# A two-layer decoder on eight cores: the retention stage projects the raw stream, and the layer norm's deviations enter later

## The chip, the cores and the metric

One Trainium2 chip; the kernel runs on 8 cores at once, two for each of the four batch elements, and each core stores 128 of its element's 256 rows. The cores do not exchange data. The metric is the device time of the slowest core in microseconds; lower is better. Engines: PE (TensorE), DVE (VectorE), ACT (ScalarE), POOL (GpSimd), SP (issues the transfers).

## The reference

```python
x = x + L0_attn(layernorm(x))      # stage A: windowed attention
x = x + L0_xattn(layernorm(x), ctx)  # stage B: cross attention, 8 heads
x = x + L0_ffn(layernorm(x))       # stage C: 16 experts, top 2, and a shared one
x = x + L1_attn(layernorm(x))      # stage D: retention, 16 heads of 8, below
x = x + L1_xattn(layernorm(x), ctx)  # stage E: cross attention, 16 heads
x = x + L1_ffn(layernorm(x))       # stage F: 8 experts, top 2

def layernorm(x): return (x - mean(x)) / sqrt(var(x) + 1e-5)

def L1_attn(x):                    # (4, 256, 128)
    Q, K, V = (einsum('bld,hde->bhle', x, W) for W in (Wq, Wk, Wv))
    scores = einsum('bhle,bhme->bhlm', Q, K) * decay[h, l, m] / sqrt(8)   # gamma_h ** (l - m), 0 for m > l
    out = einsum('bhlm,bhme->bhle', scores, V)
    # group norm of each head over its 8 features and all 256 rows, weight and bias
    return groupnorm(out) @ Wout
```

## The kernel before, in words

Every core computes its batch element's full 256 rows through stages A to D, in two tiles of 128 rows (`NT` = 2), and its own 128 rows in E and F. All operands stay on the chip; all matrices are float32. The order of the work is written by hand in one list, `PLAN`: each entry is "stage.step", and each engine walks the list and carries out the steps that its own table of functions knows, in that order. Engines meet only at counting semaphores: `due(name, stage, k)` is the count a wait needs. An entry `X.busy.b.n` puts n idle products (128x512, bf16, of zeros) into PE's queue with bank b of PSUM as the target; nothing reads them.

Stage D before, step by step. `sum`: DVE adds the experts' result to the stream, tile by tile, into `xs`. `busy`: eight idle products. `stats`, `aggr`: DVE's mean and variance of each row. `root`: POOL raises variance + eps to the power −0.5 into `rstd`, one instruction for each tile. `xn`: DVE subtracts the mean and multiplies by `rstd`. `turn`: PE transposes; `xnT` (ACT, tile 0) and `xnT1` (DVE, tile 1) copy the transposed tiles from PSUM. `qkv`: PE multiplies by the weights: turned keys to bank 6, turned queries to bank 5, natural keys of tile 0 to bank 4, values to bank 7. `lift` (five steps, DVE): keys with their decay (`kTd`), queries of tile 0 and 1 spread over four heads with their decay (`qTd`), natural keys with decay (`kd`), queries of tile 1 with decay (`st_q`). `vp`, `vs`: ACT copies tile 0's values, and all values into their places in `vd`. `s1`: PE's scores, tile 0 to banks 0 to 3, then tile 1 to banks 4 to 7. `sm`: ACT copies the first quarter of the scores ("unit" 0) to SBUF, and `sm0`: POOL multiplies it by the causal pattern. `mask`: DVE masks units 1, 2, 3 straight from PSUM. `st`, `stA`, `ub`: the state that tile 0 hands to tile 1: PE's product of `kd` and `vp`, ACT's copy, POOL's product with the heads' blocks. `o`: PE's products of masked scores and values in the order of units 1, 2, 0, then the state times `st_q`, then unit 3. The group norm and the output projection follow, and stage E.

Of the kernel before, what the change touches and what calls it, by code (L numbers as in the profile page):

```python
# [16 lines left out]
P = 128  # L17
# [27 lines left out]
       ("d_gqb", 512), ("d_gq", 128), ("d_gkT", 128), ("d_gk", 128), ("d_gblk", 128), ("d_avg", 128), ("causal", 128)]  # L45
# [20 lines left out]
for names, per in [  # L66
        ("xt0 xnT0", dict.fromkeys("ABCDEF", 1)),
        ("ve rs", {"A": 2, "B": 2, "C": 2, "D": 2, "E": 1, "F": 1}),
        ("xn", {"A": 2, "B": 2, "C": 2, "D": 2, "E": 1}),
# [59 lines left out]
for name in """  # L129
# [12 lines left out]
    D.owno D.av D.busy.3.4 D.gv D.gv D.gv D.gr D.gv D.norm D.yi D.y E.busy.3.8 E.stats E.aggr E.root E.xn E.rb E.cen E.cen E.cen
    E.cen E.cen E.cen E.turn E.xnT E.q E.busy.3.2 E.qzA E.qzA E.s1 E.s1 E.mx E.s1 E.mx E.busy.3.2 E.cl E.mt E.busy.4.3 E.qdA E.s2
    E.mx E.p E.mx E.cl E.mt E.busy.1.2 E.qdV E.s2 E.p E.pc E.den E.p E.pv E.pc E.den E.pv E.p E.pc E.den E.pv E.pc E.den E.pv E.on
    E.on E.yi E.busy.4.1 E.y F.stats F.aggr F.root F.xnT F.lg F.gu F.gu F.route F.route F.pick F.pick F.nml F.pl F.pick F.pick
    F.weigh F.weigh F.gw F.gw F.tu F.th F.gw F.gw F.tu F.busy.6.11 F.h F.th F.ht F.h F.ht F.z F.hT F.z F.out F.hT
# [16 lines left out]
def bass_decoder_kernel(nc, x, ctxT, rows, wctx, packs, out):  # L163
    with ExitStack() as ctx:
# [192 lines left out]
        def _(pool):  # L357
# [91 lines left out]
            def group_root(stage, k):  # L449
# [5 lines left out]
                    "cw3": weight_parts, "sm0": causal_first, ("D", "ub"): retention_state, "gr": group_root,  # L455
# [5 lines left out]
        def _(pe):  # L461
            mm, tr = nc.tensor.matmul, nc.tensor.transpose

            def turn(stage, k):
# [339 lines left out]
            def head_average(stage, k):  # L804
# [9 lines left out]
                    ("A", "o"): window_values, ("D", "qkv"): retention_project, ("D", "o"): retention_values}  # L814
# [4 lines left out]
        def _(act):  # L819
# [579 lines left out]
```

## Time and profile before

| | us |
|---|---|
| three runs | 95.51, 97.05, 95.65; median 95.65 |
| the profiled execution | 95.47 |
| its span, first to last instruction, slowest core | 93.6 |
| spans of the eight cores | 93.0 to 93.6 |
| granted TensorE clock | 0.999 to 1.000 on all cores |

The profiled execution is one run with the profiler on; its span is about 1.9 us shorter than its time, which also holds what lies before the first and after the last instruction. Times in the rows count from the start of the span. The length of one PE instruction contains its way through the array, so instructions queued behind each other overlap: the distance between starts is the cost of one in a queue.

### The profile page before, as it was taken

Reading aid. Unit: us, or ns where it says so; the run is one execution under the profiler, and the core shown is the slowest. Engines: PE = TensorE matmul, PEld = TensorE weight load, DVE = VectorE, ACT = ScalarE, POOL = GpSimd, SP = SyncE. Lnnn points to the kernel's source line nnn. Section 1 sums busy time; section 2 is a strip of 40 time slices with the busy share of each in tenths; the row PEclk is TensorE's granted clock in tenths of the full one; section 3 lists DMA queues with packets and bytes.
Section 4 is the critical chain, followed back from the end, with each engine's and each line's share of the span. In section 5 each row is a group of like instructions: output and inputs, shape, how many; then the busy total and the mean of one; then the engine's idle time right before and its main releaser. Section 6 shows DMA issues by size and latency. Waiting matters only on the chain.

```text
span 93.6 us, 1946 instructions; the slowest of 8 cores (93.0 to 93.6 us)
## 1 busy us (share of the span) xinstructions
PE 81.3 (87%) x755; PEld 53.4 (57%) x755; DVE 59.6 (64%) x177; ACT 27.9 (30%) x69; POOL 19.0 (20%) x43
## 2 busy tenths in 40 slices
PE   4999998688879969999999689996897889989880
PEld 1348884465668538976887272554351448767250
DVE  1433836549577855978966668975629965558820
ACT  5114664200479023424110116100120368111330
POOL 7800206970000220130000401802200000002600
PEclk9999999999999999999999999999999999999999
DMA  1979999920000000000000000000000000000000
GB/s 46 216 224 304 326 312 304 349 101 4 0 0 7 0 0 0 0 7 0 0 0 0 0 0 4 7 0 0 0 0 0 4 0 0 7 0 0 0 7 28
DMA packets 1673, 5.28 MB, mean 56 GB/s; under 512 B 320, under 2 KB 928, under 8 KB 1536
## 3 DMA queue, kind: packets, MB, share of 16 engines
q1 hardware_dynamic: 1664, 5.15, 18.1%
q8 instruction: 6, 0.10, 0.5%
q14 instruction: 3, 0.02, 0.1%
HBM read 5.09 MB, written 0.07 MB: 55 GB/s over the span
## 4 chain that ended last, share of the span: by engine, by line
PE 62%; DVE 18%; ACT 7%; issue 5%; POOL 4%; DVEq 0%; POOLq 0%
PE ps L475 10%; PE ps L689 9%; PE ps L726 5%; PE ps L589 5%; POOL rstd L399 3%; PE ps L573 3%; PE ps L535 2%; PE ps L538 2%; PE ps L576 2%; PE ps L797 2%; ACT pT L868 2%; DVE rden L1083 2%; PE ps L468 2%; PE ps L635 2%; PE ps L548 1%
## 5 line engine op out<-in xcount | busy, mean ns | idle before, releaser
L475 PE MATMUL ps<-idle_in 128*128 128x512 bf16 x77 | 22.5, 416 | 1.2 <-DVE idle_in L1292 1.2
L399 POOL TENSOR_TENSOR rstd<-mv,neghalf 128x1 f32<-128x1 f32 x10 | 5.4, 551 | 47.0 <-DVE mv L982 46.9
L475 PEld LDWEIGHTS ps<-idle_in 128*128 128x128 bf16 x77 | 7.7, 106 | 8.9 <-issue 3.1
L689 PE MATMUL ps<-xnT,pack 128*128 128x256 f32 x36 | 9.0, 387 | 0.0
L868 ACT ACTIVATE pT<-ps 128x1024 f32<-128x1024 f32 x8 | 7.8, 1022 | 3.5 <-PE ps L573 1.9
L825 ACT COPY xnT<-ps 128x128 f32<-128x128 f32 x6 | 1.6, 265 | 19.5 <-PE ps L468 15.7
L689 PEld LDWEIGHTS ps<-xnT,pack 128*128 128x128 f32 x36 | 6.5, 190 | 1.2 <-issue 0.2
L887 ACT ACTIVATE th<-ps 128x256 f32<-128x256 f32 x9 | 3.5, 383 | 9.6 <-PE ps L689 9.1
L1059 DVE TENSOR_REDUCE shift_E<-ps 128x4 f32<-128x1024 f32 x4 | 4.7, 1221 | 2.0 <-PE ps L538 2.0
L1059 DVE TENSOR_REDUCE shift_B<-ps 128x4 f32<-128x1024 f32 x4 | 4.6, 1219 | 1.5 <-PE ps L535 1.5
L726 PE MATMUL ps<-pack,hT 128*128 128x128 f32 x36 | 5.1, 283 | 0.0
L726 PEld LDWEIGHTS ps<-pack,hT 128*128 128x128 f32 x36 | 4.7, 191 | 0.6 <-issue 0.2
L1142 DVE SCALAR_TENSOR_TENSOR ga<-th,ps 128x256 f32<-128x256 f32 x9 | 3.7, 416 | 2.0 <-ACT th L887 2.0
L535 PE MATMUL ps<-kC_B,qC_B 32*128 32x256 f32 x32 | 3.1, 393 | 0.9 <-DVE shift_B L1059 0.6
L1147 DVE SCALAR_TENSOR_TENSOR hT<-ga,ps 128x256 f32<-128x256 f32 x9 | 3.8, 418 | 0.1
L976 DVE BATCH_NORM_STATS2 stats<-ps 128x6 f32<-128x128 f32 x6 | 1.7, 297 | 3.2 <-PE ps L635 3.1
L468 PE MATMUL ps<-first,xn 128*128 128x128 f32 x9 | 3.1, 343 | 0.8 <-DVE xn L986 0.7
L413 POOL TENSOR_SCALAR kE<-kC_E,pack 128x256 f32<-128x256 f32 x4 | 3.6, 924 | 0.4 <-ACT kC_E L843 0.4
L1229 DVE TENSOR_TENSOR scm<-ps,pack 128x1024 f32<-128x1024 f32 x3 | 3.5, 1219 | 0.4 <-PE ps L775 0.4
L538 PE MATMUL ps<-kE,qC_E 32*128 32x512 f32 x16 | 3.1, 624 | 0.6 <-DVE shift_E L1059 0.6
L1071 DVE TENSOR_SCALAR pT<-pT 128x1024 f32<-128x1024 f32 x4 | 2.8, 694 | 1.3 <-ACT pT L868 1.2
L1159 DVE TENSOR_TENSOR hT<-hT,ps 128x256 f32<-128x256 f32 x8 | 3.3, 418 | 0.5 <-PE ps L714 0.4
(195 smaller groups left out, 146.1 us busy)
## 6 DMA issues: line engine op xcount, KB each, us to landing
pack<-pack_dram SPq DMA_DIRECT2D x1, 1736.0 KB, 11.8
pack<-pack_dram SPq DMA_DIRECT2D x1, 897.0 KB, 14.2
pack<-pack_dram SPq DMA_DIRECT2D x1, 772.0 KB, 15.0
pack<-pack_dram SPq DMA_DIRECT2D x2, 192.0 KB, 10.2
rows_sb<-rows_dram SPq DMA_DIRECT2D x1, 320.0 KB, 6.1
wctx_sb<-wctx_dram SPq DMA_DIRECT2D x1, 288.0 KB, 5.4
pack<-pack_dram SPq DMA_DIRECT2D x1, 257.5 KB, 3.0
first<-x_dram SPq DMA_DIRECT2D x1, 192.0 KB, 2.4
```

The costliest lines, as they stand in the source:

```text
L399: G.tensor_tensor(rstd[:, k:k + 1], mv[:, k, 1:2], neghalf[:, 0:1], ALU.pow).then_inc(sem("rs"), 1)
L468: tr(ps[:, T_BANK[stage][k], 0:P], xn[:, k, :], ident).then_inc(sem(f"xt{k}"), 1)
L475: mm(ps[:, bank, :], idle_in[:, 0:P], idle_in[:, :], start=True, stop=True)
L535: last = mm(ps[:, S1_BANK["B"][r][g], T * SEQ:(T + 1) * SEQ], qC["B"][row_tile(g), T, r * P:(r + 1) * P], kC["B"][row_tile(g), T, :], star ...
L538: last = mm(ps[:, S1_BANK["E"][r][g], :], qC["E"][row_tile(g), r, :], kE[row_tile(g), r].rearrange("p a n -> p (a n)"), start=True, stop=True)
L589: last = mm(ps[32 * c:32 * c + 32, banks[stage][k // pairs], 0:P], lhs(HEADS[stage] // QUADS * c + slot, slot, t), p, start=(k % pairs == ...
L689: last = mm(ps[:, k % 4, n * SEQ:(n + 1) * SEQ], lhs, xnT[:, :], start=True, stop=True)
L726: last = mm(ps[:, 7, t * DM:(t + 1) * DM], hT[:, k, t * P:(t + 1) * P], w, start=(k == 0 and t == 0), stop=(k == BLOCKS), skip_group_check ...
L868: A(pT[:, 2 * k:2 * k + 2, :], two_banks(*S2_BANK[stage][k]), ACT.Exp, scale=(DM // HEADS[stage]) ** -0.5).then_inc(sem("p"), 1)
L1059: V.tensor_reduce(o, scores, AX.X, ALU.max, negate=True).then_inc(sem("mx"), 1)
L1142: V.scalar_tensor_tensor(ga[:, k % 2], th[:, k % 3], 1.0, ps[:, k % 4, 0:SEQ], ALU.add, ALU.mult).then_inc(sem("ga"), 1)
L1147: V.scalar_tensor_tensor(hT[:, k], ga[:, k % 2], 0.5, ps[:, k % 4, SEQ:2 * SEQ], ALU.mult, ALU.mult).then_inc(sem("h"), 1)
```

## The change

Layer norm is linear but for the reciprocal deviation r of each row: norm(x) W = r (x C) W, with C = I − 1/128 (the centring matrix), and C can be multiplied into W. The change uses that for stage D.

- `wc`, `wD`: PE multiplies the three weight matrices (384 columns) by `cen` into bank 6, ahead of stage C's idle products, which drop from seven to four and move to bank 7; ACT copies the result to `wD` behind stage C's first tanh. `cen` adds 128 columns to the weight pack of stage D.
- `turn` transposes the raw stream `xs` as soon as each tile is summed; the eight idle products ahead of it become one. Both copies of the transposed tiles are on ACT (`xnTb`). DVE's `xn` of stage D is gone; its statistics follow behind.
- r of the key rows and the query rows must now enter the scores and the state. `rq`: DVE squares `rstd`. `rbp`: two PE products spread `rstd` over all partitions, turned, beside the natural keys in bank 4. `mk`: DVE builds for each tile a mask, causal pattern times r of the query times r squared of the key (the second r belongs to the value), which takes the place of the causal pattern in `sm0` and `mask`. `vp` on ACT gets r squared as its scale. `rbc`: ACT copies tile 1's spread deviations to `rb`, and `qr`: POOL multiplies the queries in `st_q` by them.
- The values' projection becomes a step of its own (`dv`) behind `rbp`. The second scores, which overwrite bank 4, also wait for `rb`.

The diff, cut to its core ("..." stands for lines left out; the plan's other lines are only re-wrapped):

```diff
-       ("d_gqb", 512), ("d_gq", 128), ("d_gkT", 128), ("d_gk", 128), ("d_gblk", 128), ("d_avg", 128), ("causal", 128)]
+       ("d_gqb", 512), ("d_gq", 128), ("d_gkT", 128), ("d_gk", 128), ("d_gblk", 128), ("d_avg", 128), ("causal", 128), ("cen", 128)]
...
-        ("xn", {"A": 2, "B": 2, "C": 2, "D": 2, "E": 1}),
+        ("xn", {"A": 2, "B": 2, "C": 2, "E": 1}),
...
+        ("wd wD rbp mk rb qr", {"D": 1}),
...
-    B.ks B.on B.p B.on B.pv B.den B.den B.pv B.on B.clear B.yi B.yi B.y B.on C.stats B.sel C.aggr B.y C.busy.6.7 C.root C.stats
-    C.aggr C.root C.xn C.xn C.turn C.xs C.xnT C.xs C.turn C.xnT1 C.lg C.route C.gu C.th C.gu C.busy.5.2 C.route C.pl C.gu C.th C.ga
...
-    C.gu C.z C.ga C.th C.cb C.cwh C.z C.h C.cwh C.z C.ga C.cwh C.h C.z C.cwh C.z C.sum C.sum D.busy.1.8 D.stats D.aggr D.stats
-    D.root D.aggr D.root D.xn D.xn D.turn D.xnT D.turn D.xnT1 D.qkv D.lift D.lift D.vp D.lift D.vs D.lift D.s1 D.lift D.s1 D.sm D.st
-    D.stA D.sm0 D.ub D.mask D.mask D.mask D.ownx D.ownx D.o D.busy.3.2 D.o D.o D.o D.st2 D.o D.busy.3.3 D.st2 D.st2 D.st2 D.owno
...
+    B.ks B.on B.p B.on B.pv B.den B.den B.pv B.on B.clear B.yi B.yi B.y B.on C.stats B.sel C.aggr B.y D.wc C.busy.7.4 C.root C.stats
+    C.aggr C.root C.xn C.xn C.turn C.xs C.xnT C.xs C.turn C.xnT1 C.lg C.route C.gu C.th D.wD C.gu C.busy.5.2 C.route C.pl C.gu C.th
...
+    C.cwh C.gu C.z C.ga C.th C.cb C.cwh C.z C.h C.cwh C.z C.ga C.cwh C.h C.z C.cwh C.z C.sum C.sum D.busy.1.1 D.turn D.xnT D.turn
+    D.xnTb D.stats D.aggr D.stats D.root D.aggr D.root D.qkv D.lift D.rq D.lift D.lift D.rbp D.dv D.vp D.mk D.mk D.vs D.lift D.rbc
+    D.lift D.s1 D.s1 D.qr D.sm D.st D.stA D.sm0 D.ub D.mask D.mask D.mask D.ownx D.ownx D.o D.busy.3.2 D.o D.o D.o D.st2 D.o
...
+        wD = sb("wD", [P, 3, DM])
+        rsq = sb("rsq", [P, NT])
+        maskr = sb("maskr", [P, NT, P])
+        rb = sb("rb", [P, P])
...
             def causal_first(stage, k):
...
+                pool.wait_ge(sem("mk"), due("mk", "D"))
...
-                G.tensor_tensor(v, v, W["causal"].unsqueeze(1).unsqueeze(1).to_broadcast([P, 2, QUADS, P]),
+                G.tensor_tensor(v, v, maskr[:, 0].unsqueeze(1).unsqueeze(1).to_broadcast([P, 2, QUADS, P]),
...
+            def queries_deviation(stage, k):
+                pool.wait_ge(sem("qn"), due("qn", "D"))
+                pool.wait_ge(sem("rb"), due("rb", "D"))
+                G.tensor_tensor(st_q[:, P:2 * P], st_q[:, P:2 * P], rb[:, :], ALU.mult).then_inc(sem("qr"), 1)
             def gate_times_up(stage, k):
...
             def turn(stage, k):
+                if stage == "D":
+                    pe.wait_ge(sem("x"), due("x", "C", k + 1))
+                    tr(ps[:, T_BANK["D"][k], 0:P], xs[:, k, :], ident).then_inc(sem(f"xt{k}"), 1)
+                    return
...
+                    pe.wait_ge(sem("wD"), due("wD", "D"))
...
+            def centre_weights(stage, k):
+                pe.wait_ge(sem("pack4_in"), 16)
+                mm(ps[:, 6, 0:3 * DM], W["cen"], pack_sb[4][:, 0:3 * DM], start=True, stop=True).then_inc(sem("wd"), 1)
             def retention_project(stage, k):
-                pe.wait_ge(sem("pack4_in"), 16)
+                pe.wait_ge(sem("wD"), due("wD", "D"))
...
-                mm(ps[:, 6, 0:SEQ], W["d_wk"], xnT[:, :], start=True, stop=True).then_inc(sem("q"), 1)
-                mm(ps[:, 5, 0:SEQ], W["d_wq"], xnT[:, :], start=True, stop=True).then_inc(sem("q"), 1)
-                mm(ps[:, 4, 0:P], xnT[:, 0:P], W["d_wk"], start=True, stop=True)
+                mm(ps[:, 6, 0:SEQ], wD[:, 1], xnT[:, :], start=True, stop=True).then_inc(sem("q"), 1)
+                mm(ps[:, 5, 0:SEQ], wD[:, 0], xnT[:, :], start=True, stop=True).then_inc(sem("q"), 1)
+                mm(ps[:, 4, 0:P], xnT[:, 0:P], wD[:, 1], start=True, stop=False, skip_group_check=True)
+            def spread_deviation(stage, k):
+                pe.wait_ge(sem("rs"), due("rs", "D"))
+                for c in range(NT):
+                    last = mm(ps[:, 4, (c + 1) * P:(c + 2) * P], rstd[:, c:c + 1].to_broadcast([P, P]), ident,
+                              start=False, stop=(c == NT - 1), skip_group_check=True)
+                last.then_inc(sem("rbp"), 1)
+            def retention_values_project(stage, k):
...
-                    last = mm(ps[:, 7, t * P:(t + 1) * P], xnT[:, t * P:(t + 1) * P], W["d_wv"], start=True, stop=True)
+                    last = mm(ps[:, 7, t * P:(t + 1) * P], xnT[:, t * P:(t + 1) * P], wD[:, 2], start=True, stop=True)
...
             def retention_state(stage, k):
...
+                    pe.wait_ge(sem("rb"), due("rb", "D"))
...
-                    pe.wait_ge(sem("qn"), due("qn", "D"))
+                    pe.wait_ge(sem("qr"), due("qr", "D"))
...
+            def second_turn_copy(stage, k):
+                act.wait_ge(sem("xt1"), due("xt1", "D"))
+                copy(xnT[:, P:2 * P], ps[:, T_BANK["D"][1], 0:P]).then_inc(sem("xnT1"), 1)
+            def centred_weights(stage, k):
+                act.wait_ge(sem("wd"), due("wd", "D"))
+                copy(wD[:, :, :].rearrange("p n d -> p (n d)"), ps[:, 6, 0:3 * DM]).then_inc(sem("wD"), 1)
+            def deviation_copy(stage, k):
+                act.wait_ge(sem("rbp"), due("rbp", "D"))
+                act.wait_ge(sem("mk"), due("mk", "D"))
+                act.wait_ge(sem("kn"), due("kn", "D"))
+                copy(rb[:, :], ps[:, 4, 2 * P:3 * P]).then_inc(sem("rb"), 1)
             def first_values(stage, k):
...
-                copy(vp[:, :], ps[:, 7, 0:P]).then_inc(sem("vp"), 1)
+                act.wait_ge(sem("rq"), 1)
+                A(vp[:, :], ps[:, 7, 0:P], ACT.Identity, scale=rsq[:, 0:1]).then_inc(sem("vp"), 1)
             def state_copy(stage, k):
...
-                    dve.wait_ge(sem("v"), due("v", "D"))
+                    dve.wait_ge(sem("rbp"), due("rbp", "D"))
...
+            def deviation_square(stage, k):
+                dve.wait_ge(sem("rs"), due("rs", "D"))
+                V.tensor_tensor(rsq[:, :], rstd[:, :], rstd[:, :], ALU.mult).then_inc(sem("rq"), 1)
+            def causal_deviation(stage, k):
+                if k == 0:
+                    dve.wait_ge(sem("rq"), 1)
+                    dve.wait_ge(sem("rbp"), due("rbp", "D"))
+                last = V.scalar_tensor_tensor(maskr[:, k], ps[:, 4, (k + 1) * P:(k + 2) * P], rsq[:, k:k + 1], W["causal"], ALU.mult, ALU.mult)
+                if k == NT - 1:
+                    last.then_inc(sem("mk"), 1)
             def causal(stage, k):
...
+                if k == 0:
+                    dve.wait_ge(sem("mk"), due("mk", "D"))
...
-                                W["causal"].unsqueeze(1).unsqueeze(1).to_broadcast([P, 2, QUADS, P]), ALU.mult).then_inc(sem("mx"), 1)
+                                maskr[:, n // 2].unsqueeze(1).unsqueeze(1).to_broadcast([P, 2, QUADS, P]), ALU.mult).then_inc(sem("mx"), 1)
             def own_stream(stage, k):
...
+        "cen": np.eye(P) - 1.0 / DM,
...
```

## Rows read from the trace of the kernel before

**Rows 1.** The page: the chain that ended last by engine.
```profile
PE 62%; DVE 18%; ACT 7%; issue 5%; POOL 4%; DVEq 0%; POOLq 0%
```

**Rows 2.** Chain of waits in time order, stage D: start us, length us, what.
```profile
53.93 0.69 PE ps L751 x2
...
55.91 1.18 PE ps L775 x8
57.10 1.02 ACT scm L941
...
60.89 0.42 PE ps L785 x2
61.31 0.62 PE ps L797 x16
```

**Rows 3.** Timeline, stage D: start us, length us, engine, line, operation, count, [idle before].
```profile
50.61 0.49 DVE L1165 TENSOR_TENSOR xs<-ps,xs 128x128 f32<-128x128 f32 x2 [0.80 <-PE ps L726]
...
51.62 1.07 POOL L399 TENSOR_TENSOR rstd<-mv,neghalf 128x1 f32<-128x1 f32 x2 [10.94 <-DVE mv L982]
...
52.61 0.33 PE L468 MATMUL ps<-first,xn 128*128 128x128 f32 x1 [0.31 <-DVE xn L986]
...
52.97 0.27 ACT L825 COPY xnT<-ps 128x128 f32<-128x128 f32 x1 [4.82 <-PE ps L468]
...
53.49 0.29 DVE L991 COPY xnT<-ps 128x128 f32<-128x128 f32 x1 [0.42 <-PE ps L468]
...
54.71 0.42 DVE L1212 TENSOR_TENSOR kTd<-ps,pack 128x256 f32<-128x256 f32 x1 [0.93 <-PE ps L751]
54.87 0.39 PE L753 MATMUL ps<-pack,xnT 128*128 128x128 f32 x2
...
55.07 0.69 DVE L1217 TENSOR_TENSOR qTd<-ps,pack 128x512 f32<-128x512 f32 x1
...
55.09 0.61 PE L755 MATMUL ps<-pack,xnT 128*128 128x128 f32 x4
55.73 0.27 ACT L932 COPY vp<-ps 128x128 f32<-128x128 f32 x1 [2.50 <-PE ps L755]
...
56.11 0.56 ACT L925 COPY vd<-ps 128x64 f32<-128x64 f32 x4
...
56.47 0.28 DVE L1223 TENSOR_TENSOR st_q<-ps,pack 128x128 f32<-128x128 f32 x1
56.93 0.34 PEld L775 LDWEIGHTS ps<-qTd,kTd 32*128 32x128 f32 x8 [0.71 <-issue]
...
57.10 3.49 DVE L1229 TENSOR_TENSOR scm<-ps,pack 128x1024 f32<-128x1024 f32 x3 [0.35 <-PE ps L775]
58.19 2.00 POOL L441 TENSOR_TENSOR scm<-scm,pack 128x1024 f32<-128x1024 f32 x1 [5.50 <-ACT scm L941]
...
60.15 0.41 POOL L435 TENSOR_TENSOR ub<-st_q,pack 128x128 f32<-128x128 f32 x1
```

**Rows 4.** Groups by line: busy us, mean ns; a scale, a lane operand.
```profile
L1247 DVE SCALAR_TENSOR_TENSOR osel<-ps,pack,osel 128x128 f32<-128x128 f32 x1 | 0.4, 351 | 0.0
...
L860 ACT ACTIVATE qS_B<-ps,pack 128x128 f32<-128x128 f32 x2 | 0.6, 364 | 5.2 <-PE ps L548 5.2
```

**Rows 5.** Timeline of stage C's start, and the group of a 384-column copy.
```profile
32.12 1.67 PE L475 MATMUL ps<-idle_in 128*128 128x512 bf16 x7
...
37.40 0.38 ACT L887 ACTIVATE th<-ps 128x256 f32<-128x256 f32 x1
...
38.44 0.16 DVE L1129 RECIPROCAL rsl<-sml 128x2 f32<-128x2 f32 x1
...
L904 ACT COPY vA<-ps 128x384 f32<-128x384 f32 x1 | 0.5, 479 | 0.1
```

**Rows 6.** Chain of waits at the start; stretch: PE, PEld, DVE, ACT, POOL busy, clock.
```profile
1.19 4.02 PE ps L475 x9
...
51.00:54.00 3.00, 2.02 (x10) 0.77 (x7) 1.85 (x8) 0.27 (x1) 1.07 (x2) 1.00 0.00 0
```

More of the change, by code:

```diff
@@ L134 @@
     B.mx E.kx B.s1 B.mx B.mt B.busy.6.2 B.qdA B.mx B.s2 B.p B.mx B.mt B.busy.4.1 B.qdV B.p B.s2 B.ks B.ks B.pv B.pv B.den B.den B.p
-    B.ks B.on B.p B.on B.pv B.den B.den B.pv B.on B.clear B.yi B.yi B.y B.on C.stats B.sel C.aggr B.y C.busy.6.7 C.root C.stats
-    C.aggr C.root C.xn C.xn C.turn C.xs C.xnT C.xs C.turn C.xnT1 C.lg C.route C.gu C.th C.gu C.busy.5.2 C.route C.pl C.gu C.th C.ga
-    C.pick C.h C.pick C.pick C.weigh C.gu C.z C.th C.ga C.weigh C.h C.busy.5.2 C.gu C.cw3 C.cw3 C.cw3 C.cw3 C.cw3 C.th C.ga C.h C.gu
@@ L138 @@
-    C.th C.ga C.h C.th C.cwt C.cwT C.ga C.h C.gu C.cb C.cb C.ga C.h C.th C.gu C.cwh C.cwh C.z C.z C.cb C.ga C.th C.cwh C.z C.h C.cwh
-    C.gu C.z C.ga C.th C.cb C.cwh C.z C.h C.cwh C.z C.ga C.cwh C.h C.z C.cwh C.z C.sum C.sum D.busy.1.8 D.stats D.aggr D.stats
-    D.root D.aggr D.root D.xn D.xn D.turn D.xnT D.turn D.xnT1 D.qkv D.lift D.lift D.vp D.lift D.vs D.lift D.s1 D.lift D.s1 D.sm D.st
-    D.stA D.sm0 D.ub D.mask D.mask D.mask D.ownx D.ownx D.o D.busy.3.2 D.o D.o D.o D.st2 D.o D.busy.3.3 D.st2 D.st2 D.st2 D.owno
@@ L142 @@
[L142 to L145, printed above, removed]
@@ L146 @@
-    F.weigh F.weigh F.gw F.gw F.tu F.th F.gw F.gw F.tu F.busy.6.11 F.h F.th F.ht F.h F.ht F.z F.hT F.z F.out F.hT
+    B.ks B.on B.p B.on B.pv B.den B.den B.pv B.on B.clear B.yi B.yi B.y B.on C.stats B.sel C.aggr B.y D.wc C.busy.7.4 C.root C.stats
+    C.aggr C.root C.xn C.xn C.turn C.xs C.xnT C.xs C.turn C.xnT1 C.lg C.route C.gu C.th D.wD C.gu C.busy.5.2 C.route C.pl C.gu C.th
+    C.ga C.pick C.h C.pick C.pick C.weigh C.gu C.z C.th C.ga C.weigh C.h C.busy.5.2 C.gu C.cw3 C.cw3 C.cw3 C.cw3 C.cw3 C.th C.ga C.h
@@ new lines @@
+    C.gu C.th C.ga C.h C.th C.cwt C.cwT C.ga C.h C.gu C.cb C.cb C.ga C.h C.th C.gu C.cwh C.cwh C.z C.z C.cb C.ga C.th C.cwh C.z C.h
+    C.cwh C.gu C.z C.ga C.th C.cb C.cwh C.z C.h C.cwh C.z C.ga C.cwh C.h C.z C.cwh C.z C.sum C.sum D.busy.1.1 D.turn D.xnT D.turn
+    D.xnTb D.stats D.aggr D.stats D.root D.aggr D.root D.qkv D.lift D.rq D.lift D.lift D.rbp D.dv D.vp D.mk D.mk D.vs D.lift D.rbc
+    D.lift D.s1 D.s1 D.qr D.sm D.st D.stA D.sm0 D.ub D.mask D.mask D.mask D.ownx D.ownx D.o D.busy.3.2 D.o D.o D.o D.st2 D.o
@@ new lines @@
+    D.busy.3.3 D.st2 D.st2 D.st2 D.owno D.owno D.av D.busy.3.4 D.gv D.gv D.gv D.gr D.gv D.norm D.yi D.y E.busy.3.8 E.stats E.aggr
+    E.root E.xn E.rb E.cen E.cen E.cen E.cen E.cen E.cen E.turn E.xnT E.q E.busy.3.2 E.qzA E.qzA E.s1 E.s1 E.mx E.s1 E.mx E.busy.3.2
+    E.cl E.mt E.busy.4.3 E.qdA E.s2 E.mx E.p E.mx E.cl E.mt E.busy.1.2 E.qdV E.s2 E.p E.pc E.den E.p E.pv E.pc E.den E.pv E.p E.pc
+    E.den E.pv E.pc E.den E.pv E.on E.on E.yi E.busy.4.1 E.y F.stats F.aggr F.root F.xnT F.lg F.gu F.gu F.route F.route F.pick
@@ L147 @@
+    F.pick F.nml F.pl F.pick F.pick F.weigh F.weigh F.gw F.gw F.tu F.th F.gw F.gw F.tu F.busy.6.11 F.h F.th F.ht F.h F.ht F.z F.hT
+    F.z F.out F.hT
 """.split():
@@ L454, in _ @@
             todo = {"clear": clear_step, "root": root, "bias": residual_bias, "kx": keys_apart,
-                    "cw3": weight_parts, "sm0": causal_first, ("D", "ub"): retention_state, "gr": group_root,
+                    "cw3": weight_parts, "sm0": causal_first, ("D", "ub"): retention_state, ("D", "qr"): queries_deviation, "gr": group_root,
                     "tu": gate_times_up}
@@ L813, in _ @@
                     ("A", "qkv"): window_project, ("A", "scores"): window_scores, ("A", "turn_p"): window_turn,
-                    ("A", "o"): window_values, ("D", "qkv"): retention_project, ("D", "o"): retention_values}
+                    ("A", "o"): window_values, ("D", "qkv"): retention_project, ("D", "wc"): centre_weights, ("D", "rbp"): spread_deviation, ("D", "dv"): retention_values_project, ("D", "o"): retention_values}
             for do, stage, k in order(todo):
@@ L941, in first_scores @@
                 copy(unit_scores(0), unit_banks(0)).then_inc(sem("p"), 1)
-            todo = {("C", "xs"): stream_copy, "xnT": turn_copy, ("B", "kz"): keys_copy, ("E", "kz"): keys_copy, "qzA": queries_copy, "qdA": queries_shifted, "sel": selectors, "p": exponentials, "pl": router_exp, "th": gate_tanh,
+            todo = {("C", "xs"): stream_copy, ("D", "xnTb"): second_turn_copy, ("D", "wD"): centred_weights, ("D", "rbc"): deviation_copy, "xnT": turn_copy, ("B", "kz"): keys_copy, ("E", "kz"): keys_copy, "qzA": queries_copy, "qdA": queries_shifted, "sel": selectors, "p": exponentials, "pl": router_exp, "th": gate_tanh,
                     "cwT": weights_copy, "hT": hidden_copy, ("A", "kz"): window_lift, ("A", "vs"): window_values_copy,
@@ L1288, in _ @@
                     ("A", "qz"): window_queries, ("A", "max"): window_max, ("A", "share"): window_share,
-                    ("D", "lift"): retention_lift,
+                    ("D", "lift"): retention_lift, ("D", "rq"): deviation_square, ("D", "mk"): causal_deviation,
                     ("D", "mask"): causal, ("D", "ownx"): own_stream, ("D", "owno"): own_output,
```

## Prediction

> **What bounds the kernel now.** I read the page first: the chain that ended last lies 62% on TensorE (PE), 18% on VectorE (DVE), and the rest on ScalarE (ACT), GpSimd (POOL) and issue [rows 1]. The kernel is one dependent chain through six stages; what counts is which links of stage D the change takes out and what then comes last. The chain of waits of stage D shows that [rows 2], and the timeline of the same stretch gives each instruction its time [rows 3].
>
> The chain enters stage D when the second half of the stream is summed (50.61 + 0.49 = 51.10 us) [rows 3]. From there to the first projection at 53.93 it runs through the normalisation: statistics, the two powers on POOL until 52.69, DVE's scaled copies, a transpose, and the copy of its result. Then come projection, DVE's lifts of keys and queries, the first scores at 55.91, their masking, the values' products. The last batch of values starts at 61.31, behind the state's product (60.89) [rows 2], which waited for POOL: POOL masks one quarter of the scores in 2.00 us (58.19 to 60.19) and then the state in 0.41 us [rows 3]. DVE's three masks end at 57.10 + 3.49 = 60.59, so DVE has about 0.6 us to spare at the last batch. Two limits thus follow each other: the front (until the first scores), then ACT's copy, POOL's mask, POOL's state.
>
> **The front, removed and moved.** The transposes of D no longer wait for statistics. The second half is in place at 51.10, and PE, with seven of the eight idle products gone, takes it at about 51.2 (links between engines in these rows cost 0.03 to 0.15 us). Before, the first transpose started at 52.61 and ACT's copy of it at 52.97, 0.36 us later [rows 3]. Now ACT makes both copies: the first at about 51.3, the second when it is turned (51.2 + 0.36) and ACT is free (51.3 + 0.27), so at about 51.6, done at 51.86. With the 0.14 us that lay between DVE's copy and the projection before (53.49 + 0.29 to 53.93) [rows 2, 3], the projection starts at 52.0: **1.9 us earlier**. The second POOL power still ends at 52.69, since DVE's statistics keep their place and only its two scaled copies go.
>
> **What then comes late.** All times follow the start Q = 52.0.
>
> PE: keys, queries and the natural keys take 55.09 − 53.93 = 1.16 us until the values' products begin [rows 3]. The two products that spread the deviation are put ahead of these; the nearest rows are the values' own, two products (four instructions) in 0.61 with the tail of the last, some 0.22 each in the queue. So 0.44 us more, and PE is through with the values, too, at 52.0 + 1.16 + 0.44 + 0.44 = 54.04. The powers (52.69) are there when PE reaches the spread at 53.2.
>
> DVE: the keys' lift started 0.78 us after the projection (54.71 − 53.93), now 52.78; the square of the deviations (two numbers per lane) costs a start of some 0.1; the first queries' lift starts 0.36 after the keys' before and 0.46 now, 53.24, and is done after 0.69 us at 53.9. The first scores, which began 0.15 after it (55.76 to 55.91), could start at 54.05: PE and DVE arrive together, 1.85 us earlier. Of the spread's 0.44 us only what exceeds DVE is paid, here next to nothing.
>
> The second scores overwrite banks 4 to 7, among them the spread deviations. Before, they followed the first without a gap, at 56.93. Now they wait for a new chain. On DVE, the product of the late queries started 1.40 us after the first queries' lift (56.47 − 55.07) [rows 3], behind the second queries' lift and the natural keys. Two masks now stand between, each 0.35 us alone by a row with two tensors and a scalar [rows 4]; queued instructions overlap by nearly 0.1 (the second queries' lift in 1.40 − 0.69), so 0.27 each. The late queries thus start at 53.24 + 1.40 + 0.54 = 55.18 and end at 55.46; the natural keys are done some 0.2 before, 55.26. ACT: the values arrive at 55.73 − 53.93 + 0.44 after Q, 54.24. Their first copy now reads a scale per lane: 0.36 instead of 0.27 us [rows 4]. The four copies of the other values started 0.38 after it; with 0.1 more they run from 54.7 to 55.3. Then the deviation's copy, 0.27 us, also held by DVE's natural keys (55.26): 55.35 to 55.62. So the second scores start at about 55.7, **1.25 us earlier** than before instead of 1.85, and ACT's copy of the first scores, queued behind the deviation's copy, at about 55.65 instead of 57.10: **1.45 us earlier**. Who waits for it: POOL. Its new product of queries and deviation (0.41 us by the state's row) fits between 55.7 and 56.1, before the scores' copy is done (1.09 us from its start to POOL's, 57.10 to 58.19 [rows 2, 3]), so it costs nothing; without that cover it would cost its 0.41. Then the mask 56.75 to 58.75 and the state until 59.1. PE's third batch, state product and last batch follow as before, the last at 59.8 to 59.9 against 61.31.
>
> DVE's masks: the first at 55.4; the second needs the second scores, which take as long as the first (1.18 [rows 2]), 56.9; two masks take 3.49 × 2/3 = 2.33, so the third ends at 59.25, before 60.59. PE wants it at 59.8, so DVE is again some 0.5 us early. **The sum for stage D is 1.9 − 0.05 (first scores) − 0.4 (ACT's copy behind the scaled copy and the deviation's copy) = 1.45 us.**
>
> **Stage C's share.** The centring product has 384 columns; two products of 256 took 54.87 − 53.93 = 0.94 us [rows 2, 3], so 0.70 for it. It takes the place of three of seven idle products (seven took 1.67 us, 0.24 each with the tail, 0.72 for three) [rows 5]. Net nothing; −0.1 to +0.1 by the rounding of both. Its copy on ACT is priced by a row of the same shape, 0.48 us [rows 5]. It goes ahead of the router's exponentials and the second tanh, which then starts at about 37.9 instead of 37.40. DVE takes up the router's result with the reciprocal at 38.44, 0.5 us after the exponentials would now end, and the gate right behind it: hidden. Without this cover it would cost its 0.48. The extra 128 columns of the weight pack are a transfer that nothing waits for at 32 us: on the path of stage C's start stand only PE, DVE and POOL.
>
> **Bounds of what the trace does not show.** The spread loads weights from one column repeated 128 times. Low end: nothing, since PE and DVE arrive together. High end: each as dear as a 256-column product, 0.47, which shifts the first scores, values and ACT's chain by about 0.4. I take 0.22, because size and passes are those of that row. The deviation's copy: low end nothing (if it starts before the first scores are done, ACT's chain is 0.35 earlier); high end 0.36 plus a wait of 0.1. The masks: as long as the keys' lift (0.42 each [rows 3]) they add 0.15 to the second scores, whose masks have 0.5 to spare; as short as a copy (0.27) they save as little.
>
> **Rivals.** (1) *The front's gain arrives whole.* If the deviation's copy gets ahead of the first scores, 1.9 us are kept: 95.47 − 1.9 = 93.6. For it: ACT idles until 54.24. Against it: the copy needs DVE's natural keys, the sixth DVE step after Q, and the plan puts four value copies ahead. (2) *The new wait eats more.* Spread at its high end and stage C's copy uncovered: 1.45 − 0.4 − 0.48 = 0.6, so 94.9. Against it: the nearest rows have the same shape. (3) *TensorE's clock falls*, the case that ends slower than before. Seven idle products (1.67 us) leave the front, so PE now has a thin stretch from 50.6 to 52.0 with 0.55 us of transposes. At the kernel's start nine idle products took 4.02 us, 0.45 each, the level of 1.2 GHz; in the body seven took 1.67, the level of 2.4 GHz [rows 5, 6]. If the level fell in the thin stretch, PE's part of the 8.0 us from projection to last batch (53.93 to 61.93), at PE's 62% of the chain [rows 1, 2] 5.0 us, would double at most; if the level came back after 4 us of slow work as at the start, half of it, 2.5. The middle gives 95.47 − 1.45 + 3.75 = 97.8. Against it: the stretch from 51 to 54 was only 2.02 of 3.00 us busy and kept a granted clock of 1.00 [rows 6]; the same stretch moved ahead is about 2.1 of 3 us busy in the new order, since projection and spread close up. It decides only if the new 50.6 to 52.0 counts as idle.
>
> The Trainium skill, "TensorE: Matmul & The Clock Gate", Part 1 (the HAM clock gate), has the throttled state as the default and activity as what releases it. By that rule removing idle products speaks for rival 3; this trace's 67% busy stretch that kept its level speaks against. By the rule the time would be the rival's, by the row the forecast's.
>
> **How the numbers follow.** The profiled execution took 95.47 us for a span of 93.6; the runs' median is 95.65, 0.18 more. The forecast is 95.47 − 1.45 = 94.0 on the first basis, 94.2 on the second; I give 94.1. Chances: forecast 0.70, rival 1 0.14, rival 2 0.10, rival 3 0.06. A change of 2% (1.9 us, below 93.7) is about what this measurement can tell from none. Faster by over 2%: rival 1 and the forecast's edge, 0.19. Slower by over 2%: rival 3, 0.06. Within: 0.75. The range runs from rival 1 with 0.2 us of scatter, 93.4, to rival 2 with the same, 95.1; it leaves out rival 3 and edges.
>
> **What would show it.** In the new profile: first projection near 52.0; first scores near 54.1 and behind it a gap of about 0.6 us before the second scores (55.7), which before had none; ACT's copy of the scores near 55.6; DVE's masks from 55.4 with a short wait before the second; the values' last batch near 59.8; everything from stage E on shifted alike, and stage C's end unchanged at 50.6. I am wrong if idle products in D or E take 0.45 instead of 0.24 us, if the end of stage C moves, or if the second scores follow the first without a gap.

## The result, and the profile after

The changed kernel took **94.67 us** in the median of 20 runs (94.39 to 95.48), the kernel before, on the same chip, 95.87 in the median of as many. Some runs of a kernel fall into a slower state (here one of 104.22 us before), and ratios leave those out. The ratio is 0.989, 95% interval 0.9873 to 0.9908: about 1.05 us less, which is real and under 2%. The forecast was 94.1 with a range from 93.4 to 95.1, "within 2%" the likeliest.

The profiled execution of the changed kernel took 94.39 us for a span of 92.4 on its slowest core, core 5; before it was 95.47 for 93.6. The page's head, its part 4, and one group of its part 5 (busy us, mean ns of one, idle time before):

```profile
span 92.4 us, 1948 instructions; the slowest of 8 cores (91.5 to 92.4 us)
...
PE 54%; DVE 22%; ACT 7%; issue 6%; POOL 4%; DMA 3%; DVEq 0%; ACTq 0%; POOLq 0%
...
L1295 DVE TENSOR_TENSOR scm<-ps,maskr 128x1024 f32<-128x1024 f32 x3 | 3.6, 1222 | 0.5 <-PE ps L809 0.5
```

TensorE's share of the chain fell and VectorE's rose against [rows 1]. That comparison says little of the gain, since the chain can follow another of two nearly equal paths; the stage itself has to be read. The chain of waits of stage D after, which answers to [rows 2] (start us, length us, what):

```profile
51.59 0.27 ACT xnT L859
51.85 0.21 ACT xnT L965
...
52.20 0.69 PE ps L774 x2
...
52.97 0.42 DVE kTd L1262
...
53.47 0.56 DVE qTd L1267
...
54.58 0.60 DVE maskr L1285 x2
55.18 0.21 DVE kd L1271
...
55.49 0.28 ACT rb L976
55.77 0.35 issue
56.12 1.14 PE ps L809 x8
57.26 0.42 PE ps L795 x2
57.67 0.57 PE ps L831 x16
58.25 0.54 PE ps L492 x2
58.79 1.03 PE ps L831 x32
59.82 0.42 PE ps L819 x2
60.24 0.62 PE ps L831 x16
```

The timeline of the same stretch has what the chain leaves out; it answers to [rows 3]:

```profile
50.88 0.49 DVE L1215 TENSOR_TENSOR xs<-ps,xs 128x128 f32<-128x128 f32 x2 [0.80 <-PE ps L744]
...
53.80 0.61 PE L788 MATMUL ps<-wD,xnT 128*128 128x128 f32 x4
...
54.34 1.14 PE L809 MATMUL ps<-qTd,kTd 32*128 32x512 f32 x8
...
55.65 1.02 ACT L991 COPY scm<-ps 128x1024 f32<-128x1024 f32 x1
55.90 0.46 POOL L455 TENSOR_TENSOR st_q<-st_q,rb 128x128 f32<-128x128 f32 x1 [2.94 <-ACT rb L976]
...
56.75 2.37 POOL L448 TENSOR_TENSOR scm<-scm,maskr 128x1024 f32<-128x1024 f32 x1 [0.40 <-ACT scm L991]
...
57.31 2.36 DVE L1295 TENSOR_TENSOR scm<-ps,maskr 128x1024 f32<-128x1024 f32 x2 [0.47 <-PE ps L809]
...
58.72 0.83 PEld L831 LDWEIGHTS ps<-scm,vd 128*32 128x32 f32 x32 [0.42 <-DVE scm L1295]
...
59.08 0.41 POOL L441 TENSOR_TENSOR ub<-st_q,pack 128x128 f32<-128x128 f32 x1
```

How to compare the two: the start of stage D, where the second half of the stream is summed, is at 51.10 us before [rows 3] and at 50.88 + 0.49 = 51.37 here. This offset comes from ahead of stage B, where the same core differs by some tenths from execution to execution, so every time has to be taken from that point. So taken, the first projection comes at 0.83 us (2.83 before), the first scores at 2.97 (4.81), the values' last batch at 60.24 − 51.37 = 8.87 (10.21). The idle 0.47 us in front of VectorE's second mask is the new wait. The line at 58.72 shows TensorE's weight load (PEld) for the second batch of values, released by that mask.

Measured in the same way on each of the 8 cores, from the end of the stream's sum to the start of the last statistics of the group norm, **stage D took 10.85 us before and 9.52 after, on every core within 0.02: 1.33 us less.** From the start of B to that sum both kernels take 37.37 (37.35 to 37.42), and from D's end to the end of the span 31.3 or 31.4 on average, 31.2 to 31.7 by core. Thus stage C's centring product and copy cost nothing. The answer to [rows 5], the timeline at the start of stage C and at its gates:

```profile
32.42 0.81 PE L769 MATMUL ps<-pack 128*128 128x384 f32 x2
...
33.07 1.03 PE L492 MATMUL ps<-idle_in 128*128 128x512 bf16 x4
...
37.08 0.47 ACT L969 COPY wD<-ps 128x384 f32<-128x384 f32 x1
...
37.95 0.40 ACT L921 ACTIVATE th<-ps 128x256 f32<-128x256 f32 x1
```

Of the stage's 1.33 us the ratio shows 1.05 (0.88 to 1.21). Over the runs of after_again and of the kernel before beside it (below), the mean of the cores' spans fell by 1.14 us (93.25 to 92.11) and the slowest core's by 1.06 (93.69 to 92.63); the time outside the span is 0.1 longer. In the one profiled execution of each, the mean span fell by 1.29.

### The profile page after: what moved, and what is told of

It is laid out like the page before. It is cut to its first block, busy times and chain, and to the rows that moved or that the text cites. A ratio compares the mean times of both kernels' runs of the same rounds, so it can differ in the third digit from the quotient of the medians.

```text
span 92.4 us, 1948 instructions; the slowest of 8 cores (91.5 to 92.4 us)
## 1 busy us (share of the span) xinstructions
PE 79.7 (86%) x751; PEld 52.4 (57%) x751; DVE 59.6 (65%) x177; ACT 28.7 (31%) x72; POOL 19.9 (22%) x44
## 4 chain that ended last, share of the span: by engine, by line
PE 54%; DVE 22%; ACT 7%; issue 6%; POOL 4%; DMA 3%; DVEq 0%; ACTq 0%; POOLq 0%
PE ps L706 9%; PE ps L492 5%; PE ps L744 5%; PE ps L606 4%; DMA first<-x_dram 3%; DVE rden L1133 3%; PE ps L590 3%; PE ps L552 3%; PE ps L593 2%; PE ps L555 2%; PE ps L831 2%; POOL rstd L405 2%; ACT pT L902 2%; PE ps L485 2%; PE ps L652 2%
## 5 line engine op out<-in xcount | busy, mean ns | idle before, releaser
L492 PE MATMUL ps<-idle_in 128*128 128x512 bf16 x67 | 19.8, 413 | 1.2 <-DVE idle_in L1358 1.2
L492 PEld LDWEIGHTS ps<-idle_in 128*128 128x128 bf16 x67 | 6.7, 107 | 8.0 <-issue 3.3
L1295 DVE TENSOR_TENSOR scm<-ps,maskr 128x1024 f32<-128x1024 f32 x3 | 3.6, 1222 | 0.5 <-PE ps L809 0.5
L1133 DVE RECIPROCAL rden<-ps 128x128 f32<-128x128 f32 x3 | 2.9, 952 | 0.8 <-PE ps L606 0.8
```

The source lines that it names most:

```text
L492: mm(ps[:, bank, :], idle_in[:, 0:P], idle_in[:, :], start=True, stop=True)
L1133: step_done(V.reciprocal(rden[:, u], ps[:, SUM_BANK[stage][u], 0:P]), "sums")
```

## The experiments

In all of them "before" is run on the same chip, ratios are to it, with 95% intervals, and stage D is measured as above.

**after_again**: the changed kernel unaltered, beside the next.

> The changed kernel itself, for a comparison on one chip with the variants. In its trace stage D (from the second half of the stream being summed to the second group statistics) is 1.33 us shorter on every core, 10.85 to 9.52 us. Theory 1 (the stage is all there is): a ratio of 0.986, 1.33 us under the kernel before. Theory 2 (something outside stage D takes 0.3 us back, such as the longer transfer of the weights): 0.989 as the first measurement had it, with stages A, B or F longer in the trace.

94.69 us against 95.59, 0.9909 (0.9888 to 0.9931); D 9.51 to 9.53 by core. The result repeats.

**cen_only**: the kernel before with nothing but the wider weight pack. It answers whether the part of the gain that gets lost goes into the extra transfer.

```
-("causal", 128)]
+("causal", 128), ("cen", 128)]
+        "cen": np.eye(P) - 1.0 / DM,
```

> The kernel before with only the 128 more columns (64 KB) in the weight pack of stage D; nothing reads them. Theory 1: nobody waits for them, the time is that of the kernel before within 0.1 us (ratio 1.000). Theory 2 (the larger transfer slows the first loads that it shares the transfer engines with): 0.1 to 0.3 us slower (1.001 to 1.003), with the first normalisation later.

95.58 us, 0.9999 (0.9985 to 1.0013), D 10.85. The transfer costs nothing that these runs can tell; the missing 0.2 to 0.3 us are not there.

**mask_shift8**: GpSimd's mask took 2.37 us where the same shape took 2.00 before [rows 3]. The new mask tile is moved by 8 bytes in SBUF. The tiles allocated behind it move along; the scores `scm`, GpSimd's other operand, lie ahead of it and stay.

```
-        maskr = sb("maskr", [P, NT, P])
+        maskr_sb = sb("maskr", [P, NT * P + 2])
+        maskr = maskr_sb[:, 2:2 + NT * P].rearrange("p (t l) -> p t l", t=NT)
```

94.36 us, 0.9862 (0.9837 to 0.9887). Its timeline on core 3, where D starts at 51.58:

```profile
56.34 1.14 PE L810 MATMUL ps<-qTd,kTd 32*128 32x512 f32 x8 [0.66 <-ACT rb L977]
56.95 1.99 POOL L449 TENSOR_TENSOR scm<-scm,maskr 128x1024 f32<-128x1024 f32 x1 [0.39 <-ACT scm L992]
...
57.54 2.35 DVE L1296 TENSOR_TENSOR scm<-ps,maskr 128x1024 f32<-128x1024 f32 x2 [0.50 <-PE ps L810]
...
58.90 0.41 POOL L442 TENSOR_TENSOR ub<-st_q,pack 128x128 f32<-128x128 f32 x1
...
59.96 0.49 PE L820 MATMUL ps<-st_q,ub 128*128 128x128 f32 x2
```

The place of the tile made the whole difference on GpSimd, 2.37 to 1.99 us. Yet D took 9.49 to 9.52 us: the state is ready at 59.31 and its product starts at 59.96, behind TensorE's own queue. So GpSimd is not the last link here, and in the changed kernel it is not the last one alone; whether it ties there is settled by early_copy32. The expected gain in the stage was a miss. The ratio is below that of after_again beside it (0.9909), with intervals that just do not meet; but the stage is the same and so is the mean of the cores' spans (92.08 and 92.11), so from four runs I claim no gain.

**late_on_dve**: the deviation's copy on ScalarE and the queries' product on GpSimd go; VectorE multiplies decay by spread deviation and the late queries by that. The 8-byte shift is kept.

```
-    ... D.vs D.lift D.rbc D.lift D.s1 D.s1 D.qr D.sm D.st
+    ... D.vs D.lift D.rq2 D.lift D.s1 D.s1 D.sm D.st
...
-  copy(rb[:, :], ps[:, 4, 2 * P:3 * P]).then_inc(sem("rb"), 1)
...
+  step_done(V.tensor_tensor(rb[:, :], ps[:, 4, 2 * P:3 * P], W["d_gq"], ALU.mult), "late")
+  V.tensor_tensor(st_q[:, P:2 * P], ps[:, 5, P:2 * P], rb[:, :], ALU.mult).then_inc(sem("qn"), 1)
```

> As the shifted mask, and the late queries' deviation is applied on DVE: DVE multiplies the decay by the spread deviations (0.28 us) and then the queries by that. ACT's copy of the deviations and POOL's product are gone. Theory 1 (the deviation's copy on ACT holds both ACT's copy of the scores and the second scores): ACT's copy starts right behind the first scores, 0.1 to 0.2 us earlier, the second scores 0.2 us earlier, stage D 0.1 to 0.15 us shorter than with the shifted mask alone. Theory 2 (the 0.2 us more on DVE cost as much as the copy did): no difference, because DVE's masks start 0.2 us later and end last.

94.56 us, 0.9888 (0.9868 to 0.9909). ScalarE's copy of the scores started 0.10 us earlier (4.18 instead of 4.28 after D's start), and GpSimd's mask 0.11 earlier (5.27 for 5.38); VectorE's first mask was 0.2 later, the second scores unmoved at 4.75, D 9.48 to 9.52. So with GpSimd's mask at 2.00 us, neither ScalarE's copy nor that mask sets the end. What did not move is the second scores; early_copy moves them.

**busy8**: the transposes are moved as in the change, but all eight idle products stay in front of them.

```
-C.sum C.sum D.busy.1.1 D.turn
+C.sum C.sum D.busy.1.8 D.turn
```

> The changed kernel with the eight idle products ahead of the raw transposes kept (the plan's 1.1 back to 1.8). One part undone. Theory 1 (the front's gain needs PE free when the second half is summed): PE works through eight idle products (0.22 us apart) until about 1.2 us after that moment instead of 0.0, so the first projection comes about 1.1 us later and stage D is 10.6 us instead of 9.52, against 10.85 before: ratio about 0.999. Theory 2 (the gain comes from the shorter DVE part): no more than 0.2 us lost.

95.32 us against 95.48, 0.9978 (0.996 to 0.9995). D 10.60 on every core. The chain of waits on core 0:

```profile
50.26 1.73 PE ps L492 x8
...
52.71 0.68 PE ps L774 x2
```

Four fifths of the stage's gain hang on the seven idle products: with them the stage keeps 10.85 − 10.60 = 0.25 us. In the kernel before they had filled the wait for the statistics and cost nothing, as TensorE still sat idle for 0.31 us ahead of the transpose behind them [rows 3]; without that wait they are themselves the path.

**idle0, idleD0, idleE0**: if fewer idle products are better, why any? idle0 takes out the ten left in D and the eight at E's start, idleD0 the ten alone, idleE0 the eight alone.

```
idle0 and idleD0:
-    C.sum C.sum D.busy.1.1 D.turn
+    C.sum C.sum D.turn
...
-    D.o D.busy.3.2 D.o D.o D.o D.st2 D.o D.busy.3.3 D.st2
+    D.o D.o D.o D.o D.st2 D.o D.st2
...
-    D.av D.busy.3.4 D.gv
+    D.av D.gv
idle0 and idleE0:
-    D.y E.busy.3.8 E.stats
+    D.y E.stats
```

> The changed kernel with all idle products of stage D and those at the start of stage E left out (1 + 2 + 3 + 4 + 8 products). Rival 3 asks how far the margin of TensorE's clock goes. If the thin stretches still do not count, idle products later in E keep 0.38 us, granted clock 1.00, and stage D is 9.4 to 9.5 us: ratio 0.985 to 0.99. If the level falls, the products of stages D or E take about twice as long at 1.2 GHz and the kernel is 1 to 4 us slower than the changed one.

> The changed kernel without the ten idle products inside stage D (1 + 2 + 3 + 4); the eight at the start of stage E stay. With all eighteen gone the granted clock fell to 0.5 between 60 and 68 us, and not in the thin stretch of the raw transposes. If those eight alone hold the level, granted clock 1.00 throughout, idle products 0.38 us, the time of the changed kernel within 0.2 us. If the stretch of the group norm (60 to 64) is thin enough by itself, the clock falls to the lower level there and the kernel is 2 us or more slower.

> The changed kernel without the eight idle products at the start of stage E alone; those of stage D stay. If these eight bridge the thinnest stretch (normalisation of stage E), the granted clock falls to 0.5 behind it and the kernel is 2 to 4 us slower. If stage D's ten are enough, the time is that of the changed kernel.

idle0 took 99.4 us, 1.0401 (1.0369 to 1.0433); idleD0 96.51 against 95.44 (three runs, 96.44 to 96.58); idleE0 98.89 against the same 95.44 (five runs, 97.5 to 106.67). The size of the last two is rough, but every run of theirs is slower than the slowest of the changed kernel (95.48). D took 9.50 to 9.52 in all three: every microsecond is lost behind it, where the rest took 33.1 to 36.3 us in idle0, 31.4 to 33.9 in idleD0 and 31.3 to 34.7 in idleE0, differing by core, instead of 31.3. The windows show how (stretch: length; busy time and count of PE, PEld, DVE, ACT, POOL; granted clock; DMA share and GB/s). The changed kernel, core 5:

```profile
50.60:52.20 1.60, 0.98 (x7) 0.38 (x5) 1.25 (x6) 0.46 (x2) 0.31 (x1) 1.00 0.00 0
60.00:64.00 4.00, 3.15 (x30) 1.64 (x29) 2.82 (x12) 0.00 (x0) 0.58 (x1) 1.00 0.00 0
64.00:68.00 4.00, 3.54 (x17) 1.67 (x17) 2.20 (x10) 0.67 (x3) 0.55 (x1) 1.00 0.00 0
```

idle0, core 5:

```profile
60.00:64.00 4.00, 1.62 (x18) 1.06 (x10) 2.35 (x10) 0.00 (x0) 0.58 (x1) 0.80 0.00 0
64.00:68.00 4.00, 1.84 (x7) 1.29 (x7) 2.20 (x10) 0.27 (x1) 0.55 (x1) 0.50 0.00 0
68.00:72.00 4.00, 4.00 (x15) 1.19 (x12) 0.97 (x1) 0.62 (x2) 0.00 (x0) 0.50 0.00 0
```

idleD0, core 0:

```profile
60.00:64.00 4.00, 1.62 (x21) 1.16 (x22) 2.61 (x12) 0.00 (x0) 0.58 (x1) 0.86 0.00 0
64.00:68.00 4.00, 4.00 (x11) 1.48 (x10) 2.20 (x10) 0.00 (x0) 0.55 (x1) 0.50 0.00 0
```

idleE0, core 1:

```profile
60.00:64.00 4.00, 3.15 (x29) 1.70 (x29) 2.57 (x12) 0.00 (x0) 0.58 (x1) 1.00 0.00 0
64.00:68.00 4.00, 1.85 (x8) 1.25 (x7) 2.20 (x10) 0.36 (x2) 0.55 (x1) 0.75 0.00 0
68.00:72.00 4.00, 4.00 (x14) 1.20 (x12) 1.12 (x1) 0.53 (x2) 0.00 (x0) 0.50 0.00 0
```

A clock of 0.50 is the level of 1.2 GHz. Stage E's sixteen scores then cost 1116 ns each on core 5 of idle0, 625 in the changed kernel. The stretch of the transposes, though, kept its level: on core 0 of idle0 it was 0.77 us busy of 1.60 with a clock of 1.00. The group norm and the normalisation after it are the places that needed the idle products, and either set alone was not enough on most cores.

**early_copy** and **early_copy32**: built on the reading that the second scores' wait is what is left. ScalarE copies both tiles' spread deviations (256 columns) right after the spread; VectorE does the natural keys and the late queries first and builds the masks from that copy behind them. The banks are then free before the first scores end. early_copy has the 8-byte shift, early_copy32 has not.

```
-    D.rbp D.dv D.vp D.mk D.mk D.vs D.lift D.rbc
-    D.lift D.s1 D.s1
+    D.rbp D.dv D.rbc D.vp D.vs D.lift
+    D.lift D.mk D.mk D.s1 D.s1
...
-  act.wait_ge(sem("mk"), due("mk", "D"))
-  act.wait_ge(sem("kn"), due("kn", "D"))
-  copy(rb[:, :], ps[:, 4, 2 * P:3 * P]).then_inc(sem("rb"), 1)
+  copy(rb[:, :, :].rearrange("p t l -> p (t l)"), ps[:, 4, P:3 * P]).then_inc(sem("rb"), 1)
...
-  last = V.scalar_tensor_tensor(maskr[:, k], ps[:, 4, (k + 1) * P:(k + 2) * P], rsq[:, k:k + 1], W["causal"], ALU.mult, ALU.mult)
+  last = V.scalar_tensor_tensor(maskr[:, k], rb[:, k, :], rsq[:, k:k + 1], W["causal"], ALU.mult, ALU.mult)
```

> As the mask shifted by 8 bytes, and ACT copies the spread deviations of both tiles (256 columns) right behind their spread, while it idles; DVE then forms natural keys and late queries first and builds the masks from SBUF behind them. So the second scores wait only for the late queries. Theory S (the second scores' wait bounds stage D: their mask gates PE's second, third, state and last batches in order): second scores follow the first almost without a gap, 0.6 us earlier than in the changed kernel, the second mask is bound by the first, and stage D is 0.4 to 0.5 us shorter, 9.05 us: ratio near 0.984. Theory A (the chain of ACT's copy, POOL's mask and state bounds it, as the prediction had it): ACT's copy only moves by 0.15 us and the stage by no more.

> The same without the shift by 8 bytes, so POOL's mask should take 2.37 us again. With the second scores early, POOL's chain should be last: theory S then expects the 0.37 us of POOL to show, stage D about 0.2 to 0.37 us longer than with the shift. If stage D is the same in both, POOL is still covered by PE's batches.

early_copy took **94.15 us (93.8 to 94.29), 0.9849 (0.9824 to 0.9875)**, the lowest of all; D 9.07. early_copy32 took 94.37, 0.989 (0.9866 to 0.9913); D 9.40. The timeline of early_copy, core 0:

```profile
53.84 0.37 ACT L975 COPY rb<-ps 128x256 f32<-128x256 f32 x1 [1.95 <-PE ps L783]
54.18 2.20 PE L810 MATMUL ps<-qTd,kTd 32*128 32x512 f32 x16
...
54.81 0.81 DVE L1284 SCALAR_TENSOR_TENSOR maskr<-rb,rsq,pack 128x128 f32<-128x128 f32 x2
54.98 0.49 POOL L456 TENSOR_TENSOR st_q<-st_q,rb 128x128 f32<-128x128 f32 x1 [2.18 <-DVE st_q L1272]
...
55.65 3.49 DVE L1294 TENSOR_TENSOR scm<-ps,maskr 128x1024 f32<-128x1024 f32 x3
56.47 2.00 POOL L449 TENSOR_TENSOR scm<-scm,maskr 128x1024 f32<-128x1024 f32 x1 [1.00 <-ACT scm L990]
```

and that of early_copy32, core 0:

```profile
56.66 2.37 POOL L448 TENSOR_TENSOR scm<-scm,maskr 128x1024 f32<-128x1024 f32 x1 [1.00 <-ACT scm L989]
...
59.09 0.38 PEld L831 LDWEIGHTS ps<-scm,vd 128*32 128x32 f32 x16 [0.39 <-POOL scm L448]
```

The gap of 0.63 us between the two sets of scores is gone (sixteen products in one run of 2.20 us), VectorE's three masks run without a break (3.49), and the stage is 9.50 − 9.07 = 0.43 us shorter than in mask_shift8. ScalarE's copy and GpSimd's mask also start 0.10 us earlier in it; late_on_dve had the same and gained nothing by it. With the gap gone, GpSimd's rate counts: in early_copy32 the weights' load at 59.09 waits for its mask, and the 0.37 us longer mask costs 9.40 − 9.07 = 0.33.

Four kernels thus differ in two things, the second scores' start and GpSimd's mask:

| stage D, us | mask 2.37 us | mask 2.00 us |
|---|---|---|
| second scores behind a gap | 9.52 (changed kernel) | 9.50 (mask_shift8) |
| second scores without a gap | 9.40 (early_copy32) | 9.07 (early_copy) |

Either step alone brings 0.02 or 0.12 us (the 0.12 is no more than the earlier start of GpSimd's mask, 5.27 for 5.38), both together 0.45. That is the mark of two paths that end at the same time. The estimate agrees: early_copy32, which GpSimd bounds, ends 1.76 us after GpSimd's mask (7.64 to 9.40, from D's start); the changed kernel's mask ends at 5.38 + 2.37 = 7.75, which by the same 1.76 gives 9.51, and it took 9.52.

## Why the prediction held, and where it did not

- **The front** (1.9 us expected for the projection): 2.00. The projection came at 0.83 us from D's start, 0.90 expected, largely since ScalarE's two copies of the turned stream started 0.19 us apart in its queue (the second came at 51.78), not the 0.27 of a copy alone. busy8 shows that the idle products have to go for it.
- **First scores** (1.85 earlier): 1.84, at 2.97 from D's start for 2.95. The spread took 0.45 us of TensorE's queue (53.35 to 53.80) where I had 0.44, and it was not quite covered: VectorE's lift was done at 54.03 and the scores started at 54.34, where 0.14 had lain between before. So some 0.17 us of it show at this point, though neither ScalarE's copy nor the second scores waited for the first scores.
- **ScalarE's copy of the scores** (1.45 earlier): 6.00 to 4.28, so 1.72. The deviation's copy was done earlier than I had it, and the scores' copy overlaps its end (4.28 against 4.39). VectorE's two masks took 0.60 us together, about the 0.54 assumed.
- **The queries' product on GpSimd costs nothing**: right; it ran from 55.90 to 56.36 and the mask's operand came at 56.75. **GpSimd's mask as before, 2.00 us**: wrong, it took 2.37. It started at 5.38 from D's start for 5.65 expected, which hid most of this in the sum.
- **Second scores** (gap of about 0.6, at 4.60 from D's start): gap 0.63, at 4.75. The deviation's copy ended earlier than I had it (4.39 for 4.52), but the scores started 0.36 us behind it, where I had allowed 0.1. The chain calls this 0.35 issue; what it consists of no run separates.
- **The failed step is the last-link argument.** I let the values' last batch follow from ScalarE's copy, GpSimd's mask and the state, with VectorE "some 0.5 us early". There is a second path, and VectorE has no time to spare on it. The second scores end at 57.26, and from there TensorE works through its queue without a hole: the state's first product, a batch, two idle products, then the batch that needs VectorE's second mask. That mask ends at about 58.5 and releases the batch's weights at 58.72, and the batch starts at 58.79. I compared the end of VectorE's third mask with TensorE's want of it, but never the second mask and the second scores with the batch ahead in TensorE's queue. In the changed kernel this path and GpSimd's end together, as the table of four kernels shows. With GpSimd's mask at the 2.00 us that I took, the path that I summed would have ended at about 5.38 + 2.00 + 1.76 = 9.14 (an estimate), and mask_shift8, which has that mask, still took 9.50.
- **The nearness of the sum is luck.** I had 9.40 us for the stage (10.85 − 1.45), and it took 9.52. On GpSimd's path two misses nearly cancel, a mask that started 0.27 us earlier than I had it and lasted 0.37 longer; and the path that I left out happens to end at the same time.
- **Rival 1** (the whole 1.9 us) fell on the wait it named. **Rival 2**'s terms, a dear spread and an uncovered copy, are both absent: stage C's end has not moved. **Rival 3** did not occur, but idle0 shows its mechanism in this kernel, some 10 us later, behind the group norm: the part behind stage D grew by 1.8 to 5.0 us by core, where I had priced the fall at 3.75. Two readings behind that price were loose. The slow level at the kernel's start outlasted the nine products of 4.02 us, since the chain of waits of the kernel before still has an idle product at 0.43 us there, in the line below. And the profile's own granted clock reads 1.00 in that stretch, so the level there is known from the distance of the products alone, 0.45 us against 0.24.

```profile
6.07 0.43 PE ps L475
```

- **From stage to kernel**: I took 1.45 us of stage for 1.45 of time. Measured, 1.33 became 1.05 (0.88 to 1.21). cen_only excludes the extra transfer, after_again an odd series. The cores' scatter ahead of B and in the output's store, of which the slowest core takes the worst, and the 0.1 us outside the span are what is left. No run separates them, and the cause stays open.

The Trainium skill, "TensorE: Matmul & The Clock Gate", Part 1 (the HAM clock gate), makes the throttled level the default, which activity lifts. Here idle0, idleD0 and idleE0 agree, with clocks of 0.50 where 1.00 was held. In the stretch that the change thinned the rule spoke for a fall as well; the clock measured there stayed at 1.00, and that decides.

The Trainium skill, "SBUF — State Buffer", section "Who interferes with whom", lets VectorE with at most one SBUF input, outside its 2-port modes, run beside GpSimd without contention. The traces agree as far as they go. VectorE's masks read one operand from PSUM; in mask_shift8 the one ahead of GpSimd's mask took 1.23 us, and the two beside that mask took 2.35 together. GpSimd's own 2.37 us is not a matter of sharing either, since beside the same masks it went to 1.99 by the tile's place alone.

## What to carry to other kernels

Where an engine works its queue in order, compare each producer with the first instruction in that queue that needs it, not with the last; the work behind it then follows without a gap, and an engine that looks like the limiter may share that place with another path. Where one cure brings nothing, try it together with the other before calling it useless: here two cures brought 0.02 and 0.12 us alone and 0.45 together. When a wait is taken away, take away the filler that covered it too: here the gain in the stage fell from 1.33 to 0.25 us with the filler left in. Filler elsewhere may be what holds the clock, so remove it place by place with the granted clock in view.

## What the runs showed of the hardware that I had not expected

- GpSimd's product of two 128x1024 operands took 2.37 us with the mask tile at its first place and 1.99 to 2.00 with it 8 bytes further (mask_shift8, and again early_copy32 against early_copy). VectorE's product with the same tile took 1.22 us each at both places.
- The two products on VectorE that build the masks took 0.60 us with one operand in PSUM, and 0.81 with both tensors in SBUF beside GpSimd's product of 0.49 (early_copy). The same section of "SBUF — State Buffer" in the Trainium skill names two SBUF inputs as the case that contends with a GpSimd read; the direction agrees, but no run here moved GpSimd's product away.
- Without the eight idle products of stage E, two cores of one execution kept the full clock (91.9 and 92.0 us) while others fell for several us (up to 95.4), on the same program.
